# One GpSimd instruction for two neighbouring states in the selective scan of a conv-attention kernel

## The chip, the cores and the metric

The kernel runs on all 8 cores of one Trainium2 chip, as one program. The metric is the device time in microseconds (us) of the slowest core. Three runs of the kernel before gave 2269.41, 2272.29 and 2278.12 us, so the median is 2272.29 us.

## The reference, cut to what matters

Two layers are computed on an image of 2 x 256 x 48 x 48: a bidirectional selective scan (a Mamba branch forward, one on the flipped tokens), then attention with 128 heads of size 2 and a mixture of 8 experts. The change touches the selective scan alone:

```
def selective_scan(u, delta, A, Bm, Cm, D):
    dA = jnp.exp(jnp.einsum('bdl,dn->bldn', delta, A))
    dBu = jnp.einsum('bdl,bnl,bdl->bldn', delta, Bm, u)
    ...
    _, h = jax.lax.associative_scan(comb, (dA, dBu), axis=1)
    y = jnp.einsum('bldn,bnl->bdl', h, Cm)
    return y + D[None, :, None] * u
```

There are 512 channels d, 16 states n and 2304 tokens l for each image. Each state follows h(l) = dA(l) h(l-1) + dBu(l). At the end every state's row is multiplied by its row of C and the 16 states are summed.

## The kernel before, in words

Each core works for itself: it computes sorting, gates and the scan of its image, then its own share of the attention and of the experts. The stages follow one another (`sort_stage`, `gates_stage`, `scan_stage`, `project_stage`, `attention_stage`, `ffn_stage`); the next one begins when the scan is over.

`scan_stage` cuts the work into items. An item is one scan over 768 tokens on 128 partitions. The partitions hold 4 strips of 32 channels, one strip for each of 4 states, so that one item is 4 states of 32 channels. Four items (a quad, index `m`) cover the same 4 states for the 4 groups `g` of 32 channels of a channel tile. Four quads make the 16 items of a step, which is one tile of 128 channels; 4 steps make a row of 64 items (one direction `d` and one third `r` of the tokens); there are 6 rows, 3 forward and then 3 backward, 24 steps, 96 quads and 384 items (`LAST`). Item `n` passes through five hands:

- ScalarE (L1291) computes `decay`, the exponential, into a ring of 4 (`DECAYS`). In between it builds diagonal matrices for later rows (L1237), scaled copies (L1252), and keeps the last column of each h (L1267).
- TensorE makes the drive dBu in PSUM (`make_drive`). For three quads of four it is 24 small float32 products (L1180, 48 records), for the fourth 6 transposes (L1176). The drives have a ring of 3 (`DRIVES`): drive n waits until scan n-3 is done.
- VectorE runs the recurrence (L1349), `h` having a ring of 8 (`RING`). In rows with r > 0 it starts from the kept column (`s_carry` in the records), in rows with r = 0 from zero. In the backward half it also does one product with the gate for each step (L1336), after item 4 of the next step.
- GpSimd multiplies h with `crep`, the rows of C spread over the strips, into `hc`, a ring of 8 too (L1318). It waits for scan n, and every instruction counts `weighted` up by one.
- TensorE sums the states of a quad with 8 products (L1196, `sum_quad`). It waits for `weighted` of the whole quad.

TensorE's order is written out by hand: `sum_quad` of items 4k to 4k+3 stands behind drive 4k+7 (`LAG` = 4), and drive 4k+8 stands behind it. Within a step the skip term (L1208) stands behind drive 13, and the forward direction's result (L1215, backward half) behind drive 14. The SyncE queue carries all loads and stores of the stage in a fixed order too. A load of `crep` for the next row (L1080) waits there for `weighted`.

Of the kernel before, what the change touches and what calls it, by code (L numbers as in the profile page):

```python
# [9 lines left out]
ALU = mybir.AluOpType  # L10
ACT = mybir.ActivationFunctionType

P = 128
# [13 lines left out]
DT = INNER // P  # L27
# [885 lines left out]
QUAD = 4  # L913
# [6 lines left out]
def scan_stage(nc, w, u_dram, delta_dram, duT_dram, bT_dram, bc_dram, sz_dram, ydir_dram):  # L920
# [6 lines left out]
    with ExitStack() as ctx:  # L927
# [7 lines left out]
        SPAN = TOKENS // SPANS  # L935
# [5 lines left out]
        RING = 2 * QUAD  # L941
        DIRECTIONS = 2
        LAG = 4

        ITEMS = QUADS * QUAD
        STEPS = [(d, r, t) for d in range(DIRECTIONS) for r in range(SPANS) for t in range(DT)]
        ROWS_OF = [(d, r) for d in range(DIRECTIONS) for r in range(SPANS)]
        ROW_ITEMS = DT * ITEMS
        LAST = ITEMS * len(STEPS)
# [16 lines left out]
        h = sb("h", [P, RING, SPAN])  # L966
        hc = sb("hc", [P, RING, SPAN])
# [87 lines left out]
        def _(sp):  # L1055
# [17 lines left out]
            def load_rows(row, m):  # L1073
                d, r = ROWS_OF[row]
                if row:

                    sp.wait_ge(weighted, ROW_ITEMS * (row - 1) + ITEMS * (DT - 1) + QUAD * (m + 1))
                for s in range(QUAD):
                    n = QUAD * m + s
                    sp.dma_start(crep[STRIP * s:STRIP * (s + 1), m, :],  # L1080
                                 bc_dram[d, 1][n:n + 1, span(r)].broadcast_to([STRIP, SPAN])).then_inc(rows_in[m], 16)
# [69 lines left out]
        @block.tensor  # L1151
        def _(pe):
            def make_drive(n):
                q, o = divmod(n, ITEMS)
                row, t = divmod(q, DT)
                m, g = divmod(o, QUAD)
                if o == 0:
                    pe.wait_ge(duT_in[q % 3], 16 * (q // 3 + 1))
                if m == TURNED and g == 0 and q % 2 == 0:
                    pe.wait_ge(copied, BUILDS * (q // 2 + 1))  # L1160
                if t == 0 and g == 0 and m < TURNED:

                    if row == 0 and m == 0:
                        pe.wait_ge(diag_dve, BLOCKS)
                    elif row == 0 and m == 1:
                        pe.wait_ge(diag_act, BUILDS)
                    elif row == 0 and m == 2:
                        pe.wait_ge(diag_pool, BLOCKS)
                    else:
                        pe.wait_ge(diag_act, diagonals_through(row, m))  # L1170
                if n >= DRIVES:

                    pe.wait_ge(scanned, n - DRIVES + 1)
                for k in range(BLOCKS):
                    if m == TURNED:
                        last = nc.tensor.transpose(drive(n)[:, k * P:(k + 1) * P],  # L1176
                                                   scaled[:, k, q % 2, g, :, :].rearrange("p s c -> p (s c)"), ident[:, :])
                        continue
                    for s in range(QUAD):
                        last = nc.tensor.matmul(drive(n)[STRIP * s:STRIP * (s + 1), k * P:(k + 1) * P],  # L1180
                                                duT[:, q % 3, k, STRIP * g:STRIP * (g + 1)],
                                                diag[:, diag_slot(row, m), k, s, :], start=True, stop=True)
                last.then_inc(driven, 1)

            def sum_quad(quad):
                q, m = divmod(quad, QUADS)
                d, r, t = STEPS[q]
                if m == 0 and q:

                    pe.wait_ge(sums_read, q)  # L1190
                if quad == 0:
                    pe.wait_ge(consts_in, 32)
                pe.wait_ge(weighted, QUAD * (quad + 1))
                for c in range(2):
                    for g in range(QUAD):
                        last = nc.tensor.matmul(ps[STRIP * g:STRIP * (g + 1), c, 0:HALF],  # L1196
                                                strip_sum[:, :], hc[:, quad % 2 * QUAD + g, c * HALF:(c + 1) * HALF],
                                                start=(m == 0), stop=(m == QUADS - 1))
                last.then_inc(summed, 1)


            def add_skip(q):
                d, r, t = STEPS[q]
                if q == 0:
                    pe.wait_ge(skip_done, DT)
                pe.wait_ge(u_in, 16 * (q + 1))
                for c in range(2):
                    last = nc.tensor.matmul(ps[:, c, 0:HALF], skip[:, t, :], u[:, c * HALF:(c + 1) * HALF],  # L1208
                                            start=False, stop=False)
                last.then_inc(skipped, 1)  # L1210

            def add_forward(q):
                pe.wait_ge(forward_in, 16 * (q + 1 - len(STEPS) // 2))
                for c in range(2):
                    last = nc.tensor.matmul(ps[:, c, 0:HALF], ident[:, :], forward[:, ::-1][:, c * HALF:(c + 1) * HALF],  # L1215
                                            start=False, stop=False)
                last.then_inc(forwarded, 1)

            for n in range(LAST + LAG):
                if n < LAST:  # L1220
                    make_drive(n)
                    if n % ITEMS == SKIP_AT:
                        add_skip(n // ITEMS)
                    if n % ITEMS == FORWARD_AT and STEPS[n // ITEMS][0]:
                        add_forward(n // ITEMS)
                if n >= LAG and (n - LAG) % QUAD == QUAD - 1:
                    sum_quad((n - LAG) // QUAD)

# [74 lines left out]
        @block.gpsimd  # L1303
        def _(pool):
            pool.wait_ge(diag_dve, BLOCKS)
            for k in range(BLOCKS):
                build_block(pool, 2, k, diag_pool)
            for n in range(LAST):
                q, o = divmod(n, ITEMS)
                row, t = divmod(q, DT)  # L1310
                m, g = divmod(o, QUAD)
                if t == 0 and g == 0:
                    pool.wait_ge(rows_in[m], 16 * QUAD * (row + 1))
                if n >= RING:

                    pool.wait_ge(summed, n // QUAD - 1)
                pool.wait_ge(scanned, n + 1)
                pool.tensor_tensor(hc[:, n % RING, :], h[:, n % RING, :], crep[:, m, :], ALU.mult).then_inc(weighted, 1)  # L1318

        @block.vector  # L1320
        def _(dve):
            dve.wait_ge(rates_in, 32)
            dve.tensor_scalar(rates[:, :, :], rates[:, :, :], EXP_MAX, None, ALU.min).then_inc(rates_done, 1)
            dve.wait_ge(diag_in, 32)
            for k in range(BLOCKS):
                build_block(dve, 0, k, diag_dve)
                if k == 0:
                    dve.wait_ge(rates_done, EXPONENTIAL)
                    dve.tensor_scalar(rates[:, :, :], rates[:, :, :], -1.0, None, ALU.mult).then_inc(rates_done, 1)

            def multiply_gate(q):

                dve.wait_ge(summed, QUADS * (q + 1))
                dve.wait_ge(gate_in, 16 * (q + 1 - len(STEPS) // 2))
                dve.wait_ge(y_out, 16 * q)
                dve.tensor_tensor(halves(y[:, ::-1]), ps[:, 0:2, 0:HALF], halves(gate[:, ::-1]),  # L1336
                                  ALU.mult).then_inc(sums_read, 1)

            for n in range(LAST):
                q, o = divmod(n, ITEMS)  # L1340
                d, r, t = STEPS[q]
                dve.wait_ge(driven, n + 1)
                dve.wait_ge(decayed, n + 1)
                if n >= RING:

                    dve.wait_ge(weighted, n - RING + 1)
                    dve.wait_ge(carried, n // QUAD - 1)
                before = carry[:, t, o:o + 1] if r else 0.0
                dve.tensor_tensor_scan(h[:, n % RING, :], decay[:, n % DECAYS, :], drive(n), before,  # L1349
                                       ALU.mult, ALU.add).then_inc(scanned, 1)  # L1350
                if n == 0:
                    dve.wait_ge(consts_in, 32)
                    for tile in range(DT):
                        dve.tensor_scalar(skip[:, tile, :], ident[:, :], dcol[:, tile:tile + 1], None,
                                          ALU.mult).then_inc(skip_done, 1)
                if q and STEPS[q - 1][0] and o == GATE_AT:
                    multiply_gate(q - 1)
            multiply_gate(len(STEPS) - 1)
# [1053 lines left out]
```

## Time and profile before

| | us |
|---|---|
| median of three runs | 2272.29 |
| the profiled execution, whole | 2272.43 |
| its span (core 7, from first to last instruction) | 2270.4 |
| spans of the other cores | 2249.7 to 2262.2 |
| scan stage on core 7, first scan to last multiply | 565 to 1267 |
| GpSimd busy with L1318 | 687.7 |
| VectorE busy with L1349 | 440.5 + 213.8 |

The page gives busy time of each engine, then the idle time just ahead of a group of instructions and what ended it. The span is 2.0 us less than the time of the same execution. PE is TensorE's matmuls, PEld its weight loads, DVE VectorE, ACT ScalarE, POOL GpSimd, SPq the queue of SyncE. A busy time counts overlapping records once, so neighbouring instructions whose records overlap have a mean duration that is longer than their spacing.

### The profile page before, as it was taken

The numbers are of one execution on the slowest core, as the hardware profiler recorded it, in microseconds if no ns is written. First come the engines' busy times: TensorE is split into PE (matmuls) and PEld (weight loads), VectorE is DVE, ScalarE is ACT, GpSimd is POOL, SyncE is SP. The second block draws the span as 40 slices with busy tenths as digits, with TensorE's granted clock in tenths as the row PEclk, the third lists the DMA queues.
The fourth block names the chain that finished last, engine by engine and source line by source line (L and its number), as shares of the span: only waits on it lengthen the run. The fifth ranks groups of instructions, "written<-read, shape, count | busy, mean of one in ns | idle before, by whom it ended". The sixth has DMA issues, their size and how long they took to land. (4 is left out here: it accounts for less than half of the span.)

```text
span 2270.4 us, 71802 instructions; the slowest of 8 cores (2249.7 to 2270.4 us)
## 1 busy us (share of the span) xinstructions
PE 1910.2 (84%) x32388; PEld 1366.5 (60%) x32388; DVE 1321.2 (58%) x1285; ACT 1623.6 (72%) x2219; POOL 739.6 (33%) x415
## 2 busy tenths in 40 slices
PE   6589978763899999998999683888888888878998
PEld 4479944332777777777777571444444434438998
DVE  4577557796999999899999484100000000026765
ACT  4485446664998989897877155999999999962222
POOL 3000000000999999999999312000000000000000
PEclk7588998755999999999999895999999999998999
DMA  3000032334544444545453404000000000012220
GB/s 117 0 0 29 28 115 107 118 118 136 124 114 114 114 114 114 142 137 141 128 147 95 164 18 155 27 27 27 27 27 26 25 26 26 26 37 95 75 90 33
DMA packets 112002, 180.71 MB, mean 80 GB/s; under 512 B 16360, under 2 KB 75256, under 8 KB 109328
## 3 DMA queue, kind: packets, MB, share of 16 engines
q1 hardware_dynamic: 111696, 176.12, 26.2%
q8 instruction: 254, 4.16, 0.8%
q14 instruction: 52, 0.43, 0.1%
HBM read 122.24 MB, written 52.96 MB: 77 GB/s over the span
## 5 line engine op out<-in xcount | busy, mean ns | idle before, releaser
L1318 POOL TENSOR_TENSOR s_hc<-s_h,s_crep 128x768 f32<-128x768 f32 x384 | 687.7, 1870 | 11.5 <-DVE s_h L1349 11.4
L1929 ACT ACTIVATE s_probs<-s_ps 128x1536 f32<-128x1536 f32 (+1 forms) x512 | 616.8, 1410 | 11.7 <-PE s_ps L1985 10.9
L1349 DVE TENSOR_TENSOR_SCAN s_h<-s_decay,s_carry,s_ps 128x768 f32<-128x768 f32 x256 | 440.5, 1793 | 17.6 <-PE s_ps L1180 16.8
L1180 PE MATMUL s_ps<-s_diag,s_duT 128*32 128x128 f32 x13824 | 409.1, 275 | 37.8 <-issue 18.0
L1180 PEld LDWEIGHTS s_ps<-s_diag,s_duT 128*32 128x32 f32 x13824 | 389.7, 111 | 72.3 <-issue 57.6
L1291 ACT ACTIVATE s_decay<-s_delta,s_rates 128x768 f32<-128x768 f32 x384 | 357.1, 931 | 87.2 <-DVE s_h L1349 75.2
L2001 PE MATMUL s_ps<-s_probs,vaug 128*3 128x288 f32 (+7 forms) x6912 | 392.3, 337 | 0.0
L1953 DVE COPY s_y<-s_ps 128x288 f32<-128x288 f32 x64 | 29.3, 458 | 572.6 <-PE s_ps L2001 572.6
L1977 PEld LDWEIGHTS s_ps<-s_q,s_k 21*128 21x128 bf16 x3456 | 97.6, 93 | 284.6 <-ACT s_probs L1929 200.6
L1977 PE MATMUL s_ps<-s_q,s_k 21*128 21x288 bf16 (+8 forms) x3456 | 201.8, 251 | 79.7 <-ACT s_probs L1929 70.5
L1349 DVE TENSOR_TENSOR_SCAN s_h<-s_decay,s_ps 128x768 f32<-128x768 f32 x128 | 213.8, 1734 | 16.6 <-PE s_ps L1180 13.6
L1196 PE MATMUL s_ps<-s_hc,s_strip_sum 128*32 128x384 f32 x1536 | 149.2, 497 | 33.2 <-POOL s_hc L1318 31.5
L2001 PEld LDWEIGHTS s_ps<-s_probs,vaug 128*3 128x3 f32 x6912 | 120.9, 84 | 84.1 <-issue 1.9
L2222 ACT ACTIVATE s_hidden<-s_ps,s_b 128x576 f32<-128x576 f32 x64 | 47.4, 742 | 143.3 <-PE s_ps L2184 143.3
L279 PE MATMUL s_ps<-s_hat_parts,s_xn_high 128*128 128x384 f32 x432 | 119.4, 360 | 20.9 <-DVE s_hat_parts L519 20.9
L1237 ACT ACTIVATE s_diag<-s_ident,s_bT 128x128 f32<-128x128 f32 x384 | 129.1, 387 | 2.2 <-DMA s_bT<-bT 2.2
L1252 ACT ACTIVATE s_scaled<-s_duT,s_bT 128x256 f32<-128x256 f32 x288 | 127.4, 495 | 0.0
L1985 PE MATMUL s_ps<-s_eye,s_later 32*128 32x32 bf16 x2304 | 113.2, 176 | 0.0
L1196 PEld LDWEIGHTS s_ps<-s_hc,s_strip_sum 128*32 128x32 f32 x1536 | 51.5, 110 | 82.0 <-issue 42.5
L279 PEld LDWEIGHTS s_ps<-s_hat_parts,s_xn_high 128*128 128x128 f32 x432 | 83.7, 206 | 26.5 <-DVE s_hat_parts L519 15.2
L2184 PE MATMUL s_ps<-s_xsplit,expert_high 128*128 128x288 f32 x512 | 90.8, 300 | 1.0 <-ACT s_hidden L2222 1.0
L1049 POOL TENSOR_TENSOR s_diag<-s_ident,s_bT 128x512 f32<-128x512 f32 x6 | 6.0, 1040 | 254.1 <-DVE s_diag L1049 254.1
(236 smaller groups left out, 2657.2 us busy)
## 6 DMA issues: line engine op xcount, KB each, us to landing
s_delta<-delta SPq DMA_DIRECT2D x92, 384.0 KB, 4.6
expert_raw<-in_W_dram SPq DMA_DIRECT2D x16, 1024.0 KB, 7.5
s_k<-kparts SPq DMA_DIRECT2D x128, 81.0 KB
u<-s_u SPq DMA_DIRECT2D x8, 1152.0 KB, 4.6
delta<-s_big SPq DMA_DIRECT2D x8, 1152.0 KB, 4.4
duT<-xpad SPq DMA_DIRECT2D x16, 576.0 KB, 3.5
s_duT<-duT SPq DMA_DIRECT2D x24, 384.0 KB, 3.8
s_crep<-bc SPq DMA_DIRECT2D x96, 96.0 KB, 2.6
```

The costliest lines, as they stand in the source:

```text
L279: last = nc.tensor.matmul(ps[:, 2 * (t % 2) + a, 0:SORT_COLS], lhsT.bitcast(FP32R), rhs.bitcast(FP32R), start=(k == 0 and i == 0), stop=(k ...
L1180: last = nc.tensor.matmul(drive(n)[STRIP * s:STRIP * (s + 1), k * P:(k + 1) * P], duT[:, q % 3, k, STRIP * g:STRIP * (g + 1)], diag[:, dia ...
L1196: last = nc.tensor.matmul(ps[STRIP * g:STRIP * (g + 1), c, 0:HALF], strip_sum[:, :], hc[:, quad % 2 * QUAD + g, c * HALF:(c + 1) * HALF], ...
L1237: act.activation(diag[:, diag_slot(row, m), k, s, :], ident[:, :], ACT.Identity, scale=tokens_b(row)[:, k, n:n + 1]).then_inc(diag_act, 1)
L1252: act.activation(scaled[:, k, :, :, s, :], pair.rearrange("p j (g c) -> p j g c", g=QUAD), ACT.Identity, scale=tokens_b(q // DT)[:, k, n:n ...
L1291: act.activation(decay[:, n % DECAYS, :], delta[:, q % 2, g, :], ACT.Exp, scale=rates[:, d, rate:rate + 1]).then_inc(decayed, 1)
L1318: pool.tensor_tensor(hc[:, n % RING, :], h[:, n % RING, :], crep[:, m, :], ALU.mult).then_inc(weighted, 1)
L1349: dve.tensor_tensor_scan(h[:, n % RING, :], decay[:, n % DECAYS, :], drive(n), before, ALU.mult, ALU.add).then_inc(scanned, 1)
L1929: act.activation(probs[:, n % PROBS, :, 0:width], ps[:, at:at + UNIT_BANKS, 0:width], ACT.Exp, scale=HEAD_DIM ** -0.5).then_inc(probs_done, 1)
L1977: last = nc.tensor.matmul(ps[:, UNIT_BANKS * (n % 2) + b, c:c + cols], k[rows, s, kt * P:(kt + 1) * P], q[rows, s, q0:q0 + cols], start=Tr ...
L1985: last = nc.tensor.matmul(ps[:, UNIT_BANKS * (n % 2) + b, c:c + PICKED], later[rows, :], eye[rows, :], start=False, stop=True)
L2001: last = nc.tensor.matmul(ps[32 * i:32 * i + 3, Y_BANK + half, at:at + cols], vaug[:, GANG * gang + i, kt, :], probs[:, (gang * PER + m) % ...
```

## The change

Items n and n+1 (n even) are multiplied by one GpSimd instruction of 2 x 768 elements per partition in place of two of 768. The two slots of `h` and of `hc` are neighbours in the ring; the row of C is the same for both, and is read twice through a broadcast. `weighted` now counts pairs, so the four places that wait for it have their numbers divided by `PAIR`. GpSimd waits for the second of the two scans.

```diff
+        PAIR = 2
...
-                    sp.wait_ge(weighted, ROW_ITEMS * (row - 1) + ITEMS * (DT - 1) + QUAD * (m + 1))
+                    sp.wait_ge(weighted, (ROW_ITEMS * (row - 1) + ITEMS * (DT - 1) + QUAD * (m + 1)) // PAIR)
...
-                pe.wait_ge(weighted, QUAD * (quad + 1))
+                pe.wait_ge(weighted, QUAD // PAIR * (quad + 1))
...
-            for n in range(LAST):
+            for n in range(0, LAST, PAIR):
...
-                pool.wait_ge(scanned, n + 1)
-                pool.tensor_tensor(hc[:, n % RING, :], h[:, n % RING, :], crep[:, m, :], ALU.mult).then_inc(weighted, 1)
+                pool.wait_ge(scanned, n + PAIR)
+                slots = slice(n % RING, n % RING + PAIR)
+                pool.tensor_tensor(hc[:, slots, :], h[:, slots, :], crep[:, m:m + 1, :].broadcast_to([P, PAIR, SPAN]),
+                                   ALU.mult).then_inc(weighted, 1)
...
-                    dve.wait_ge(weighted, n - RING + 1)
+                    dve.wait_ge(weighted, (n - RING) // PAIR + 1)
```

## Rows read from the trace of the kernel before

**Rows 1.** The page, costliest groups: busy us, mean ns, idle before them.
```profile
L1318 POOL TENSOR_TENSOR s_hc<-s_h,s_crep 128x768 f32<-128x768 f32 x384 | 687.7, 1870 | 11.5 <-DVE s_h L1349 11.4
...
L1349 DVE TENSOR_TENSOR_SCAN s_h<-s_decay,s_carry,s_ps 128x768 f32<-128x768 f32 x256 | 440.5, 1793 | 17.6 <-PE s_ps L1180 16.8
...
L1349 DVE TENSOR_TENSOR_SCAN s_h<-s_decay,s_ps 128x768 f32<-128x768 f32 x128 | 213.8, 1734 | 16.6 <-PE s_ps L1180 13.6
```

**Rows 2.** Timeline of GpSimd, 566 to 900 us: start, length, instructions in one unbroken piece.
```profile
573.12 1.83 POOL L1318 TENSOR_TENSOR s_hc<-s_h,s_crep 128x768 f32<-128x768 f32 x1 [3.18 <-DVE s_h L1349]
...
599.76 300.77 POOL L1318 TENSOR_TENSOR s_hc<-s_h,s_crep 128x768 f32<-128x768 f32 x168
```

**Rows 3.** Timeline of VectorE, forward rows, where GpSimd never idles.
```profile
869.54 13.75 DVE L1349 TENSOR_TENSOR_SCAN s_h<-s_decay,s_carry,s_ps 128x768 f32<-128x768 f32 x8 [0.34 <-PE s_ps L1180]
883.73 6.93 DVE L1349 TENSOR_TENSOR_SCAN s_h<-s_decay,s_carry,s_ps 128x768 f32<-128x768 f32 x4 [0.45 <-PE s_ps L1180]
890.93 6.93 DVE L1349 TENSOR_TENSOR_SCAN s_h<-s_decay,s_carry,s_ps 128x768 f32<-128x768 f32 x4 [0.27 <-PE s_ps L1180]
```

**Rows 4.** Timeline of VectorE, backward rows: 16 scans without a gap between two gate products.
```profile
954.68 26.41 DVE L1349 TENSOR_TENSOR_SCAN s_h<-s_decay,s_ps 128x768 f32<-128x768 f32 x16
...
1215.54 0.94 DVE L1336 TENSOR_TENSOR s_y<-s_ps,s_gate 128x768 f32<-128x768 f32 x1
1216.39 27.39 DVE L1349 TENSOR_TENSOR_SCAN s_h<-s_decay,s_carry,s_ps 128x768 f32<-128x768 f32 x16
```

**Rows 5.** Timeline of TensorE around the first steps of row 2.
```profile
794.98 1.50 PE L1196 MATMUL s_ps<-s_hc,s_strip_sum 128*32 128x384 f32 x16 [1.55 <-POOL s_hc L1318]
796.29 5.42 PE L1180 MATMUL s_ps<-s_diag,s_duT 128*32 128x128 f32 x192
802.14 1.50 PE L1196 MATMUL s_ps<-s_hc,s_strip_sum 128*32 128x384 f32 x16 [0.43 <-POOL s_hc L1318]
...
810.39 1.17 PE L1180 MATMUL s_ps<-s_diag,s_duT 128*32 128x128 f32 x34 [2.40 <-issue]
```

**Rows 6.** Timeline of GpSimd in other stages: one large product, and products of 576.
```profile
34.60 19.97 POOL L422 TENSOR_TENSOR xpad<-xpad,s_gain_rows 128x4608 f32<-128x4608 f32 x2 [34.16 <-PE s_ps L227]
...
1342.21 1.40 POOL L1651 TENSOR_TENSOR s_square<-s_square 128x576 f32<-128x576 f32 x1 [74.86 <-ACT s_square L1623]
1343.57 2.52 POOL L1658 TENSOR_TENSOR s_rest<-s_planes,s_split 128x576 f32<-128x576 f32 x2
```

**Rows 7.** The line L422: shortest, median and longest of its two instructions, ns.
```profile
L422 POOL TENSOR_TENSOR xpad<-xpad,s_gain_rows x2: 9945/9946/9947, 34.6 to 44.6; 128x4608 f32<-128x4608 f32 x2
```

**Rows 8.** Timeline of TensorE and VectorE, scan 192 behind the sum that waited for GpSimd.
```profile
909.48 1.50 PE L1196 MATMUL s_ps<-s_hc,s_strip_sum 128*32 128x384 f32 x16 [1.54 <-POOL s_hc L1318]
...
912.35 6.69 DVE L1349 TENSOR_TENSOR_SCAN s_h<-s_decay,s_ps 128x768 f32<-128x768 f32 x4 [0.28 <-PE s_ps L1180]
```

**Rows 9.** Waits of VectorE for the drives, one line for each row of the scan (565:683, 683:798, 798:912, 912:1029, 1029:1146, 1146:1268): us, times, longest.
```profile
DVE s_h L1349 <- PE s_ps L1180: 6.3, 7, 3.0
...
DVE s_h L1349 <- PE s_ps L1180: 5.0, 11, 1.1
...
DVE s_h L1349 <- PE s_ps L1180: 4.5, 8, 1.4
...
DVE s_h L1349 <- PE s_ps L1180: 7.3, 9, 3.3
...
DVE s_h L1349 <- PE s_ps L1180: 5.3, 6, 1.5
...
DVE s_h L1349 <- PE s_ps L1180: 2.5, 1, 2.5
```

**Rows 10.** Timeline of VectorE: scans delayed by TensorE's own stalls, and two waits for GpSimd's sake.
```profile
698.44 1.81 DVE L1349 TENSOR_TENSOR_SCAN s_h<-s_decay,s_carry,s_ps 128x768 f32<-128x768 f32 x1 [0.79 <-PE s_ps L1180]
701.30 46.17 DVE L1349 TENSOR_TENSOR_SCAN s_h<-s_decay,s_carry,s_ps 128x768 f32<-128x768 f32 x27 [1.05 <-PE s_ps L1180]
...
811.72 1.82 DVE L1349 TENSOR_TENSOR_SCAN s_h<-s_decay,s_carry,s_ps 128x768 f32<-128x768 f32 x1 [1.41 <-PE s_ps L1180]
814.32 54.88 DVE L1349 TENSOR_TENSOR_SCAN s_h<-s_decay,s_carry,s_ps 128x768 f32<-128x768 f32 x32 [0.78 <-PE s_ps L1180]
```

**Rows 11.** Timeline of VectorE and TensorE at the end of the scan.
```profile
1244.54 18.86 DVE L1349 TENSOR_TENSOR_SCAN s_h<-s_decay,s_carry,s_ps 128x768 f32<-128x768 f32 x11
...
1267.41 2.79 PE L1196 MATMUL s_ps<-s_hc,s_strip_sum 128*32 128x384 f32 x16 [5.55 <-POOL s_hc L1318]
```

## The prediction

> **What bounds the kernel now.** I read the table of cores first: the cores do not wait for one another at the end, core 7 is the slowest (span 2270.4 us) and its scan stage is as long as that of the others give or take a few us, so what the scan gains on core 7 the kernel gains. Then the page's costliest groups [rows 1]. The multiply on GpSimd is the largest: 687.7 us busy and only 11.5 us idle ahead of it, in a stage of some 702 us. One would say that GpSimd bounds the stage alone. The same rows warn: VectorE's scans are busy for 440.5 + 213.8 = 654.3 us, to which 11 gate products of 0.85 us come (9 us), and idle 17.6 + 16.6 = 34.2 us. So of what GpSimd may give back, no more than those 34 us can be had, and only the part that GpSimd causes.
>
> The timelines give the pace of each. GpSimd: 168 multiplies in one piece of 300.77 us; less one record of 1.87 that is (300.77 - 1.87)/167 = 1.790 us each, 28.64 us for the 16 items of a step [rows 1, 2]. VectorE: 16 scans with a carried column in 27.39 us, and the next thing starts 0.1 us before their end, so 27.3 us a step; 16 scans from zero in 26.41 us, so 26.3; the gate product adds 0.85 (1215.54 to 1216.39) [rows 4]. TensorE: sum 1.31 us (794.98 to 796.29) and four drives 5.42 us are 6.73 us for a quad, or 26.9 a step if all quads were such [rows 5]. All three lie within 9% of each other, and that is what decides this case.
>
> **Who waits for whom.** In rows 0 to 3 (until 1049 us) GpSimd is packed. There VectorE idles a little every 4 or 8 scans, put down to TensorE's drive: 0.34, 0.45, 0.27 us [rows 3]. TensorE in turn had waited for GpSimd ahead of its sum: 1.55 and 0.43 us [rows 5]. From the start of such a sum to the scan it releases it is 912.35 - 909.48 = 2.87 us [rows 8]. So the loop is multiply, sum, drive, scan. In rows 4 and 5 the picture is another: with carried columns and the gate VectorE needs 27.3 + 0.85 = 28.15 us a step, GpSimd 28.64, and long stretches of VectorE have no gap at all [rows 4], while GpSimd only falls behind slowly.
>
> **Which idle time is GpSimd's.** The waits of VectorE for a drive, by row of the scan, are 6.3, 5.0, 4.5, 7.3, 5.3 and 2.5 us [rows 9]. Not all are due to GpSimd. TensorE stalls by itself at the start of most rows: 2.40 us in which it waited for nothing shown (810.39) [rows 5]. Such a stall shows on VectorE as 1.41 + 0.78 us, and in row 1 as 0.79 + 1.05 us [rows 10]. After it VectorE makes 27 and 32 scans without a gap, as it is then the late one. So by row: in row 0 the 3.0 us is the first scan's start, 3.3 stay; row 1 5.0 - 1.84 = 3.2; row 2 4.5 - 2.19 = 2.3; row 3 one stall of 3.3 and its echo (0.5 us, my estimate), 3.5 stay; in row 4 only what stands ahead of 1037 us, 1.1; in row 5 the single wait is a stall. Together 13.4 us are GpSimd's.
>
> **The change part by part.**
>
> *Removed: 384 multiplies of 768; added: 192 of 2x768.* What is saved is the fixed cost of one instruction in each pair. The trace has no 2x768. The nearest row above is L422 with 4608 elements, which also reads one operand through a broadcast of whole rows: 9.946 us [rows 7]. A multiply of 768 that nothing follows takes 1.83 [rows 2]. The slope is (9.946 - 1.83)/3840 = 2.11 ns an element. By it a lone pair takes 1.83 + 1.62 = 3.45 us, and the pace of packed pairs is 1.79 + 1.62 = 3.41 us against 3.58 for two of today: 0.17 us a pair, 27.3 us a step, 32 us of GpSimd's time over the stage. The nearest row below is the product of 576: from 1342.21 to the next start 1.36 us [rows 6]. From there to 1.79 at 768 the slope is 2.24 ns, a pair 3.51 us, 28.1 us a step, 13 us in all. If there is no fixed cost but 1.36/576 = 2.36 ns an element, a pair takes 3.63 us, 29.0 a step. So the bounds are -32 and +9 us of GpSimd's time. I take 3.41: the row of 4608 lies on the far side of 1536 and has the same kind of operand, and the row of 576 stands between instructions of another kind.
>
> For GpSimd the Trainium skill, GPSIMD Engine Reference, section 3.1, gives about 2.6 cycles an element of a two-input product at 1.2 GHz. By that an estimate of 2.17 ns an element comes out, close to the slope from the rows. The same page (section 2.1) says that the dispatcher costs one indirect call, tens of cycles, for each instruction, which speaks against the change: fewer instructions would save an estimated 0.04 us each, 8 us in all, where the rows give 32. That would be the second case below.
>
> *What is next.* At 27.3 us a step GpSimd is level with VectorE's carried scans (27.3) and above the scans from zero (26.3). So of row 0's 3.3 us only (28.64 - 27.3)/(28.64 - 26.3) = 57%, 1.9 us, come back. Row 3 also starts from zero but has gates in three of its steps (27.15): 2.8 of 3.5. Rows 1 and 2 give all, 3.2 + 2.3, row 4 1.1, row 5 nothing. Sum 11.3 us.
>
> *Moved: the multiply starts after the second scan of its pair.* Item 3 of a quad used to be weighted at the earliest 1.83 us after its scan, now 3.45. Count from the end of scan 3: the pair starts 0.07 later, ends at 3.52, the sum starts at 3.56, and scan 8 may start at 3.56 + 2.87 = 6.43. VectorE wants it at 4 x 1.707 = 6.83 with carry and 4 x 1.65 = 6.6 without. So 0.4 and 0.2 us are left, and steady running loses nothing. What is lost is slack: before, the sum could start when drive 7 was made, about 1.7 + 1.36 = 3.1 after scan 3, half a us earlier. A stall of TensorE therefore costs VectorE up to 0.4 us more where GpSimd was not behind; I count five of them at 0.4, 2 us back. This is bounded by nothing (the stall comes where TensorE is late anyway) and 13 us (each of the 32 quads of rows 4 and 5 loses 0.4).
>
> *The end.* The last scan ends at 1244.54 + 18.86 = 1263.40 and the last sum starts at 1267.41, 4.0 us later [rows 11]. A pair needs 3.56: 0.4 us gained, as GpSimd no longer lags there.
>
> *Waits renumbered.* VectorE's wait for a free slot of h is for a pair that was scanned 8 items earlier, 13 us ago, against at most 3.5 + 1.7 needed. What the SyncE queue waits with is the load of crep; it is released up to one item (1.7 us) later, and the stores and delta loads queued behind it with it. Their consumers are 8 or more items away, 14 us. Hidden, both; if that cover went, a late delta load would stop ScalarE and then VectorE by at most the same 1.7 us at five row starts, 8 us. The ring of hc is freed by quads as before. At the start the first pair waits for scan 1, when GpSimd idled 3.18 us for it anyway [rows 2].
>
> *Sum:* 11.3 - 2 + 0.4 = 9.7 us, about 10. The profiled execution took 2272.43 us (span 2270.4), practically the median of the runs (2272.29). Forecast 2272.4 - 10 = 2262 us. By bounds: 12 us with the slope of 4608 and no slack lost; with the slope of 576 and all 13 us of slack lost the kernel would be slower by 7.
>
> **The rivals.**
>
> *A, the instruction's own cost is small.* The pair takes 3.51 us. GpSimd stays the bound at 28.1 us a step; of the 1.34 us between 28.64 and 27.3 only 0.56 come back, 42% of 13.4 is 5.6, less 1 to 2 for slack: 4 us, 2268 us. For it the 576 rows, against it the 4608 rows. 22%.
>
> *B, more comes free than VectorE's gaps name.* Part of the stalls that I called TensorE's own (14 to 15 us of VectorE's 34) is a consequence of GpSimd, as crep loads and sums crowd where it is late; then 5 to 8 us more go: 16 us, 2256 us. For it: the stalls stand where crep is loaded. Against it: 2.40 us without any releaser [rows 5], which a semaphore of GpSimd would have named. 20%.
>
> *C, slower: the pair becomes a longer piece at the same price per element.* If the second row of the access costs as much as a new instruction, or the rate is 2.36 ns, a pair takes 3.63 us. Then GpSimd needs 29.0 us a step in all 24 steps, 9 us more than now, and in rows 4 and 5 it, no longer VectorE at 28.15, is the end: 2281 us. It decides from 3.58 us a pair on; a lone pair above 3.9 us would by its lateness alone (6.83 - 2.87 - 0.04) do the same. Against it: L422 reads rows through a broadcast at 9.946/4608 = 2.16 ns. 8%.
>
> The change can't fail to do what it says in count: the number of instructions is halved by the loop itself. That it does so and nothing is seen is case A with all slack lost.
>
> **How the numbers follow.** My case (gain of 7 to 13 us) has 50%, A 22%, B 20%, C 8%. The likeliest gives 2262 us. The range reaches from B's 2256 less its own scatter of two us, 2254, to A with its slack lost, 2272. A measurement of this kernel can tell 0.5%, 11.4 us, from no change. Faster by more than that are B and somewhat over a third of my own case: 38%. Within are the rest of it and A: 54%. Slower is C: 8%.
>
> **What the profile after would show.** A pair's spacing near 3.41 us (A: 3.51, C: above 3.58), and records of about 3.45 us. VectorE's idle ahead of L1349 falls from 34 to about 22 us; what stays are few, long waits at row starts, where TensorE shows stalls without a releaser. In forward rows the 0.24 to 0.5 us gaps every four scans are gone, and a step takes 27.3 us. GpSimd shows idle time, in rows 4 and 5 about 0.7 us a step. The last sum starts 3.6 us after the last scan. The prediction is wrong if the gaps every four scans stay while GpSimd idles: then the lateness of the pair, not its price, sets the loop.

## The result, and the profile after

The changed kernel takes 2266.94 us (median of 14 runs) against 2275.35 us for the kernel before beside it; the ratio is 0.9954, with a 95% interval of 0.9935 to 0.9973. That is 10.5 us less, 6 to 15 by the interval. Forecast were 10 us less. The ratio, its interval, the single runs named below and, for the halved single multiplies, the cores read leave out what ran at a lower clock of one half of the chip; the two medians do not, which is why they differ by 8 us and not by 10.

The page after, the lines that answer to [rows 1], and two of TensorE (busy us, mean ns, idle before them):

```profile
L1320 POOL TENSOR_TENSOR s_hc<-s_h,s_crep 128x1536 f32<-128x1536 f32 x192 | 662.0, 3498 | 34.5 <-DVE s_h L1352 34.3
...
L1352 DVE TENSOR_TENSOR_SCAN s_h<-s_decay,s_carry,s_ps 128x768 f32<-128x768 f32 x256 | 440.5, 1793 | 16.2 <-PE s_ps L1181 15.5
L1181 PE MATMUL s_ps<-s_diag,s_duT 128*32 128x128 f32 x13824 | 410.6, 277 | 43.2 <-issue 22.8
...
L1352 DVE TENSOR_TENSOR_SCAN s_h<-s_decay,s_ps 128x768 f32<-128x768 f32 x128 | 213.8, 1733 | 15.1 <-PE s_ps L1181 13.8
L1197 PE MATMUL s_ps<-s_hc,s_strip_sum 128*32 128x384 f32 x1536 | 151.0, 499 | 26.3 <-POOL s_hc L1320 24.8
```

GpSimd gives back 25.7 us of busy time and idles for 34.5 us instead of 11.5. VectorE's scans cost the same, and idle for 31.3 us on this core (core 3) against 34.2 on core 7 before. This core is the slowest because it began its scan late (at 565.8 us, where five of the others began before 557) and because TensorE stalled there for 22.8 us of "issue"; one core does not show the gain. So I took the stage on all 8 cores, from each core's first scan to the start of its last gate product, and the distance between the first scans of neighbouring rows (row 5: to the end of the last scan). These are means over the cores of one execution, in us. The scatter of the cores makes such a mean uncertain by 1 to 1.6 for the stage and by up to 0.7 for a row. Executions differ too: in eleven of the changed kernel the mean span of the eight cores lay between 2245.2 and 2256.2 us, in the profiled one at 2251.7. So stages of two kernels that differ by less than some 5 us are not told apart by this alone.

| kernel | row 0 | row 1 | row 2 | row 3 | row 4 | row 5 | stage | VectorE idle | TensorE "issue" |
|---|---|---|---|---|---|---|---|---|---|
| before | 118.2 | 114.6 | 114.5 | 116.8 | 116.7 | 114.5 | 702.1 | 29.9 | 16.2 |
| changed | 116.2 | 111.3 | 112.2 | 117.5 | 117.0 | 115.4 | 696.1 | 24.6 | 17.9 |
| forecast gain | 1.9 | 3.2 | 2.3 | 2.8 | 1.1 | 0 | | | |
| measured gain | 2.0 | 3.3 | 2.3 | -0.7 | -0.3 | -0.9 | 6.0 | | |

(TensorE "issue" is the idle time ahead of the drives that has no releaser.) The forward rows came out as forecast to 0.1 us, closer than such means can be trusted. All of the backward rows' gain is missing. In forward rows VectorE now runs for long stretches without a gap (timeline of VectorE, core 3, forward rows):

```profile
703.16 73.86 DVE L1352 TENSOR_TENSOR_SCAN s_h<-s_decay,s_carry,s_ps 128x768 f32<-128x768 f32 x43 [0.20 <-PE s_ps L1177]
...
811.13 82.41 DVE L1352 TENSOR_TENSOR_SCAN s_h<-s_decay,s_carry,s_ps 128x768 f32<-128x768 f32 x48 [1.24 <-PE s_ps L1181]
```

43 and 48 scans in one piece where [rows 3] has a gap every 4 or 8. GpSimd's pieces give the price of a pair (timeline of GpSimd, core 3, row 0, then row 3):

```profile
596.41 110.18 POOL L1320 TENSOR_TENSOR s_hc<-s_h,s_crep 128x1536 f32<-128x1536 f32 x32 [0.24 <-DVE s_h L1352]
...
953.12 27.59 POOL L1320 TENSOR_TENSOR s_hc<-s_h,s_crep 128x1536 f32<-128x1536 f32 x8 [0.49 <-DVE s_h L1352]
981.13 27.56 POOL L1320 TENSOR_TENSOR s_hc<-s_h,s_crep 128x1536 f32<-128x1536 f32 x8 [0.42 <-DVE s_h L1352]
1009.13 27.58 POOL L1320 TENSOR_TENSOR s_hc<-s_h,s_crep 128x1536 f32<-128x1536 f32 x8 [0.44 <-DVE s_h L1352]
```

(110.18 - 3.49)/31 = 3.44 us a pair against 2 x 1.790 = 3.58: 0.14 us saved, where 0.17 was forecast. In row 3 GpSimd is packed for the 8 pairs of a step and then idles 0.42 to 0.49 us: a step takes 28.0 us. VectorE over one such step, after the gate product:

```profile
951.23 18.18 DVE L1352 TENSOR_TENSOR_SCAN s_h<-s_decay,s_ps 128x768 f32<-128x768 f32 x11
969.83 6.69 DVE L1352 TENSOR_TENSOR_SCAN s_h<-s_decay,s_ps 128x768 f32<-128x768 f32 x4 [0.41 <-PE s_ps L1181]
976.73 1.75 DVE L1352 TENSOR_TENSOR_SCAN s_h<-s_decay,s_ps 128x768 f32<-128x768 f32 x1 [0.21 <-PE s_ps L1181]
978.40 0.93 DVE L1339 TENSOR_TENSOR s_y<-s_ps,s_gate 128x768 f32<-128x768 f32 x1
979.25 18.19 DVE L1352 TENSOR_TENSOR_SCAN s_h<-s_decay,s_ps 128x768 f32<-128x768 f32 x11
```

951.23 to 979.25 is 28.02 us; before, such a step could go through in 27.2 without a gap [rows 4]. And row 3 has a stall of TensorE (its timeline, then windows of core 3: length, busy us and count of PE, PEld, DVE, ACT, POOL, granted clock, DMA share, GB/s):

```profile
920.21 2.60 PE L1181 MATMUL s_ps<-s_diag,s_duT 128*32 128x128 f32 x86
927.31 4.94 PE L1181 MATMUL s_ps<-s_diag,s_duT 128*32 128x128 f32 x96 [4.50 <-issue]
```
```profile
919.00:923.00 4.00, 3.82 (x107) 3.03 (x101) 3.70 (x3) 4.00 (x10) 4.00 (x2) 1.00 1.02 245
923.00:927.00 4.00, 0.00 (x0) 0.00 (x0) 0.56 (x1) 2.60 (x5) 2.64 (x1) 0.73 1.08 233
927.00:931.00 4.00, 3.69 (x72) 3.41 (x76) 1.78 (x2) 0.80 (x1) 0.66 (x1) 0.50 0.16 57
```

TensorE executes nothing for 4.5 us and no semaphore released it. The DMA engines are full at that time. After it the granted clock is 0.50, that is 1.2 GHz. GpSimd, too, runs dry by it. That gives three suspects for the backward rows: the gate, TensorE's stalls, and the lateness of the pair that makes either of them bite.

### The profile page after: what moved, and what is told of

The parts are those of the page before. It is cut to its first block and busy times, and to the rows that moved or that the text cites. A ratio compares the mean times of both kernels' runs of the same rounds, so it can differ in the third digit from the quotient of the medians.

```text
span 2269.8 us, 71422 instructions; the slowest of 8 cores (2237.2 to 2269.8 us)
## 1 busy us (share of the span) xinstructions
PE 1914.7 (84%) x32388; PEld 1369.5 (60%) x32388; DVE 1321.8 (58%) x1285; ACT 1621.8 (71%) x2219; POOL 713.9 (31%) x223
## 3 DMA queue, kind: packets, MB, share of 16 engines
q8 instruction: 254, 4.16, 0.8%
## 5 line engine op out<-in xcount | busy, mean ns | idle before, releaser
L1320 POOL TENSOR_TENSOR s_hc<-s_h,s_crep 128x1536 f32<-128x1536 f32 x192 | 662.0, 3498 | 34.5 <-DVE s_h L1352 34.3
L1932 ACT ACTIVATE s_probs<-s_ps 128x1536 f32<-128x1536 f32 (+1 forms) x512 | 616.5, 1410 | 11.8 <-PE s_ps L1988 11.7
L1352 DVE TENSOR_TENSOR_SCAN s_h<-s_decay,s_carry,s_ps 128x768 f32<-128x768 f32 x256 | 440.5, 1793 | 16.2 <-PE s_ps L1181 15.5
L1181 PE MATMUL s_ps<-s_diag,s_duT 128*32 128x128 f32 x13824 | 410.6, 277 | 43.2 <-issue 22.8
L1181 PEld LDWEIGHTS s_ps<-s_diag,s_duT 128*32 128x32 f32 x13824 | 394.3, 112 | 74.0 <-issue 66.3
L1352 DVE TENSOR_TENSOR_SCAN s_h<-s_decay,s_ps 128x768 f32<-128x768 f32 x128 | 213.8, 1733 | 15.1 <-PE s_ps L1181 13.8
L1988 PEld LDWEIGHTS s_ps<-s_eye,s_later 32*128 32x128 bf16 x2304 | 84.6, 92 | 6.4
```

Of the source, the lines that this page charges most:

```text
L1320: pool.tensor_tensor(hc[:, slots, :], h[:, slots, :], crep[:, m:m + 1, :].broadcast_to([P, PAIR, SPAN]), ALU.mult).then_inc(weighted, 1)
L1932: act.activation(probs[:, n % PROBS, :, 0:width], ps[:, at:at + UNIT_BANKS, 0:width], ACT.Exp, scale=HEAD_DIM ** -0.5).then_inc(probs_done, 1)
L1988: last = nc.tensor.matmul(ps[:, UNIT_BANKS * (n % 2) + b, c:c + PICKED], later[rows, :], eye[rows, :], start=False, stop=True)
```

## The experiments

**Lateness without its saving.** The kernel before, with GpSimd's wait moved to the second scan of each pair.

```diff
-                pool.wait_ge(scanned, n + 1)
+                pool.wait_ge(scanned, n - n % 2 + 2)
```

> The kernel before (single multiplies of 768), but the even item of a pair also waits for the scan of the odd one: the lateness of the pair without its saving. From the first scan to the last gate product the kernel before takes 702.1 us (mean over the 8 cores of its profiled execution), the changed one 696.1. My theory (the pair wins by its price, lateness costs about 2 us where TensorE stalls): GpSimd stays packed at 1.79 us an item, stage 702 to 706 us, kernel 0 to 5 us slower than before. Rival (lateness eats a large part of the saving): stage 710 us or more, kernel 8 us slower or more.

Stage 713.0 us, 10.9 more than before; rows 120.4, 115.3, 115.2, 119.8, 117.6, 117.4. The kernel took 2283.15 us in one run, against 2265.69 to 2272.96 of the kernel before beside it. The rival is right and my 2 us for lateness were too few. The groups of GpSimd on core 3, this kernel, then the kernel before on the same core:

```profile
L1318 POOL TENSOR_TENSOR s_hc<-s_h,s_crep 128x768 f32<-128x768 f32 x384 | 688.4, 1841 | 26.2 <-DVE s_h L1349 25.3
```
```profile
L1318 POOL TENSOR_TENSOR s_hc<-s_h,s_crep 128x768 f32<-128x768 f32 x384 | 687.5, 1839 | 6.3 <-DVE s_h L1349 6.2
```

The work is the same, the idle time is what was added. Over the cores it rose from 8.3 to 18.8 us. The rows that lose are 0 (the start), 3 and 5.

**GpSimd made cheap, with and without pairs.** Each multiply covers half of the tokens.

```diff
+            pool.memset(hc[:, :, HALF:SPAN], 0.0)
...
-                pool.tensor_tensor(hc[:, slots, :], h[:, slots, :], crep[:, m:m + 1, :].broadcast_to([P, PAIR, SPAN]),
+                pool.tensor_tensor(hc[:, slots, 0:HALF], h[:, slots, 0:HALF], crep[:, m:m + 1, 0:HALF].broadcast_to([P, PAIR, HALF]),
```

> The changed kernel, but each multiply covers only the first 384 of its 768 tokens (the rest of hc is zero, so y lacks these terms): 2x384 elements, about 1.8 us a pair, and the pair is late by 1.8 us instead of 3.45. It asks what any further saving on GpSimd could bring. My theory (VectorE's pace and TensorE's own stalls are the bound now): only the steps that start from zero gain, 27.5 us to 26.3 in seven of them, and some slack comes back; stage 696 to 686 us, kernel 8 to 10 us faster than the changed one. Rival (GpSimd is still behind the stalls too): VectorE's idle time goes from 24.6 us to under 10, stage 680 us or less.

Ratio to the kernel before 0.9917 (0.9886 to 0.9949); stage 685.8 us, rows 114.0, 109.5, 111.0, 115.7, 115.5, 115.3. That is my number: 10.3 us below the changed kernel, and VectorE still idle for 18.9 us. It was wrong on the place, though. I expected the rows from zero alone to gain; rows 0 and 3 did (2.2 and 1.8), but rows 1, 2 and 4 gained 1.2 to 1.8 as well, and row 5 nothing. Rows 3 to 5 stay above 115 us even here, so what holds them is not GpSimd's price.

The same without pairs (384 multiplies of 384):

> The kernel before with each multiply over the first 384 tokens only (the rest of hc zero, y lacks these terms): no pairing, no lateness, about 0.97 us an item on GpSimd. Against the run with halved pairs it prices the pairing alone where GpSimd is no bound. My theory: within 2 us of the halved pairs, stage 684 to 688 us. Rival (lateness matters by itself): 5 us or more shorter than the halved pairs.

Ratio 0.9920 (0.9891 to 0.9949), no different from 0.9917. On cores 4 to 7 the stage was 688.7 us, against 682.8 on the same cores with pairs; TensorE's issue time there was 24 and 19 us. The stage is not within the 2 us that I expected, but it is the single multiplies that are longer, by no more than the extra issue time and the scatter explain. Where GpSimd has 300 us to spare, no cost of the pair by itself is seen.

**The sum one drive later.**

```diff
-        LAG = 4
+        LAG = 5
```

> The changed kernel with the sum of a quad standing one drive later in TensorE's order (LAG 5), so that drive 4k+8 no longer waits for the pair. If the pair's lateness costs 2 us at TensorE's stalls, as I forecast, they come back: stage 692 to 696 us, kernel 0 to 4 us faster than the changed one. Rival (lateness takes most of the saving): stage 690 us or less. Third possibility: the sum then delays the gate product of the backward steps, which waits for it after item 4, and the stage is longer by up to 12 x 0.5 us.

Stage 693.8 us, ratio 0.9975 (0.9959 to 0.9991), where the changed kernel has 0.9954. The stage lies 2.3 us below, within what two such means differ by; the kernel's time does not confirm any gain. The stage is where I expected it, and the rival's 690 us did not come, but an effect of a few us either way stays open.

**The gate moved out of the pair.**

```diff
-        READ_AT, GATE_AT = 6, 4
+        READ_AT, GATE_AT = 6, 5
```

> The changed kernel with VectorE's gate product of the backward steps after item 5 in place of item 4, so that it no longer stands between the two scans of one pair. In the changed kernel GpSimd idles 0.4 to 0.5 us once a backward step, behind the gate, and row 3 (first backward row) takes 117.5 us a core against 116.8 before, though 2.8 us of gain were forecast. My theory (the pair, ready only with its second scan, runs GpSimd dry at the gate, and GpSimd has no spare time to catch up): row 3 falls by 1.5 to 2 us and rows 4 and 5 by 0 to 1 each; stage from 696.1 to about 693 us. Rival (row 3 lost its gain to TensorE's own stalls, which fell longer in that execution): GpSimd's idle time only moves, rows 3 to 5 unchanged.

Rows 116.1, 111.6, 112.1, 115.1, 115.3, 114.1: the forward rows, which have no gate, are unchanged (by 0.1 to 0.3 us), rows 3, 4 and 5 fall by 2.4, 1.7 and 1.3. Stage 690.7 us; ratio 0.9944 (0.9925 to 0.9964), which is not told apart from 0.9954. The direction and place are as expected, the size is 5.4 us where 3 were expected. Steps of row 3 that no stall touches show what the gate's place is worth (timeline of GpSimd, core 3):

```profile
938.31 27.60 POOL L1320 TENSOR_TENSOR s_hc<-s_h,s_crep 128x1536 f32<-128x1536 f32 x8 [0.29 <-DVE s_h L1352]
966.18 27.57 POOL L1320 TENSOR_TENSOR s_hc<-s_h,s_crep 128x1536 f32<-128x1536 f32 x8 [0.28 <-DVE s_h L1352]
```

938.31 to 966.18 is 27.87 us, in place of 28.0. GpSimd still idles once a step, for 0.28 us in place of 0.42 to 0.49. That is 0.15 us a step, 2 us at most in the 12 backward steps. The rest of the 5.4 us is not shown to be the gate's: TensorE's issue time in rows 3 to 5 was 11.2 us a core here and 14.0 in the changed kernel, and two executions differ by a few us anyway.

**The stalls: less DMA.** The changed kernel without the delta loads from the third step on.

```diff
             def load_delta(q, s, groups=slice(0, QUAD)):
...
+                if q >= 2:
+                    return
...
-                    act.wait_ge(delta_in[q % 2], 16 * QUAD * (q // 2 + 1))
+                    act.wait_ge(delta_in[q % 2], 16 * QUAD)
```

> The changed kernel without the loads of delta from the third step on (the exponentials read the first two steps' values over and over, so y is not the reference's). It takes 1536 KB a step off the DMA engines, which are busy for 0.9 to 1.05 of the time where TensorE stalls without a releaser. Theory (these stalls come with crowded DMA engines, as TensorE's instructions arrive by DMA too): TensorE's idle time put down to issue ahead of the drives falls from 17.9 us a core to under 8, VectorE's idle time from 24.6 to about 12, stage 684 us. Rival (the stalls are GpSimd's doing, through its late sums): both stay as they are, stage 694 to 698 us.

The groups of TensorE on core 3:

```profile
L1183 PE MATMUL s_ps<-s_diag,s_duT 128*32 128x128 f32 x13824 | 398.7, 274 | 19.1 <-DVE s_diag L1050 14.1 <-DVE s_h L1354 3.7 <-issue 1.1
```

1.1 us of "issue" where the changed kernel had 22.8; over the cores 0.5 against 17.9. VectorE idles 10.1 us, the stage takes 679.3 us, and the rows are 115.4, 110.2, 110.4, 111.4, 112.7, 112.7. So the stalls come with the load on the DMA engines. In row 3, with the stalls gone, GpSimd's idle time at the gate is still there (timeline of GpSimd, core 3):

```profile
970.99 27.55 POOL L1322 TENSOR_TENSOR s_hc<-s_h,s_crep 128x1536 f32<-128x1536 f32 x8 [0.41 <-DVE s_h L1354]
998.98 27.57 POOL L1322 TENSOR_TENSOR s_hc<-s_h,s_crep 128x1536 f32<-128x1536 f32 x8 [0.45 <-DVE s_h L1354]
```

What comes late is TensorE's own instructions. The page of the changed kernel lists an instruction queue among the DMA queues (q8, 254 packets, 4.16 MB, so 16 KB each). These are the DMA queues of core 3 (packets, MB, share of 16 engines) around the stop of 4.5 us, from 917 to 924.2 us and from 924.2 to 927.3 us:

```profile
q1 hardware_dynamic: 739, 1.72, 97.6%
q14 instruction: 1, 0.01, 0.5%
```
```profile
q1 hardware_dynamic: 761, 0.66, 104.2%
q8 instruction: 1, 0.02, 3.1%
```

For 7 us no packet of q8 moves. One starts at 924.32 us, 8.65 us after the one before it (4.8 is the median in the stage), and lands at 925.84; TensorE runs again at 927.31, 1.5 us later. The DMA records show the same for all 53 stops of 1 us and more ahead of a drive on the eight cores: each ends 1.2 to 1.7 us after a packet of q8 landed. So do the 48 of the kernel before. Of the drives' instructions in general only 9% start at that distance from a packet. How full the DMA engines are says less: during these stops their share was anything from 0 to 1.07, and of 285 stretches of 2 us with a share above 0.9 only 30 had a stop.

**Four rows in one instruction.**

```diff
-        PAIR = 2
+        PAIR = 4
```

> The changed kernel with PAIR = 4: one multiply of 4x768 for a quad. A test of the arithmetic of lateness. A lone pair measured 3.46 us and 3.44 packed, a single 1.83 and 1.79, so four rows should take 3.46 + 2 x 1.65 = 6.8 us. The multiply can start 0.07 us after scan 3, the sum 0.04 us after it, scan 8 then 2.87 us after the sum: 9.8 us from the end of scan 3 to the start of scan 8, where VectorE would want it after 6.8. So a quad takes 9.8 us if nothing else gives, the stage 96 x 9.8 = 940 us, the kernel about 2510 us. Rival (the rings of 8 for h and hc and the 3 drives hide such a delay): stage within 30 us of 696, since GpSimd's own work gets less.

Stage 877.7 us, kernel 2448.82 us: 182 us longer than with pairs, where I expected 244 and the rival under 30. Timeline of VectorE and GpSimd (core 4):

```profile
750.62 13.75 DVE L1352 TENSOR_TENSOR_SCAN s_h<-s_decay,s_carry,s_ps 128x768 f32<-128x768 f32 x8 [5.52 <-PE s_ps L1181]
768.91 13.74 DVE L1352 TENSOR_TENSOR_SCAN s_h<-s_decay,s_carry,s_ps 128x768 f32<-128x768 f32 x8 [4.54 <-PE s_ps L1181]
```
```profile
757.69 13.55 POOL L1320 TENSOR_TENSOR s_hc<-s_h,s_crep 128x3072 f32<-128x3072 f32 x2 [5.71 <-DVE s_h L1352]
775.98 13.53 POOL L1320 TENSOR_TENSOR s_hc<-s_h,s_crep 128x3072 f32<-128x3072 f32 x2 [4.74 <-DVE s_h L1352]
```

The loop goes over two quads, not one: eight scans, one wait. GpSimd works for 13.6 us and then waits for 5, and so does VectorE. My arithmetic had the price right (6.73 us, 6.8 expected) and the loop wrong: while the first quad is multiplied and summed, the second is scanned and ready already. From the start of a multiply to the start of the next but one it is 6.73 us for the multiply, 2.87 to the first scan released, 6.83 for four scans and 0.07: 16.5 us for two quads. 18.3 were measured (757.69 to 775.98). The sum, at 2.79 us in place of 1.50, runs at the lower clock after its wait (0.53 granted from 764 to 767 us), and from it to the scan (764.56 to 768.91) are 4.35 us in place of 2.87; that is 1.5 of the 1.8 us.

The same count for the other forms, from the start of a sum to that of the next but one, shows what is left over in two quads. Single: 2.87 + 1.71 + 0.07 + 4 x 1.79 = 11.8, while GpSimd needs 8 x 1.79 = 14.3: 2.5 us to spare. Single but late: 13.5, 0.8 to spare. Pair: 2.87 + 3.41 + 0.07 + 2 x 3.44 = 13.2 of 13.8: 0.5 to spare. With the gate's 0.85 us between its two scans a pair lacks 0.3, and GpSimd idles once in a step: 0.42 to 0.49 us in row 3, so the count is short by 0.1 to 0.2.

**The stalls: the same loads, spread.**

```diff
-                    if o in (2, 4, 6, 8) and 1 <= q < len(STEPS) - 1:
-                        load_delta(q + 1, o // 2 - 1)
-                    if o == 10 and 1 <= q < len(STEPS) - 2:
+                    if o in (1, 4, 7, 11) and 1 <= q < len(STEPS) - 1:
+                        load_delta(q + 1, (1, 4, 7, 11).index(o))
+                    if o == 9 and 1 <= q < len(STEPS) - 2:
...
```

> The changed kernel with the loads of a step spread over the SyncE queue: delta at items 1, 4, 7 and 11 in place of 2, 4, 6 and 8, duT at 9, the store at 8, the forward result at 6, the gate at 13. The same bytes, less crowded. Theory (crowded DMA engines make TensorE stall): its idle time put down to issue falls from 17.9 us a core by 3 to 8, stage 688 to 693 us. Rival (the amount of loads, not their crowding, or something else): unchanged, 694 to 698 us. A third outcome is longer, if delta or the gate comes too late: then ScalarE or VectorE waits for a DMA.

Stage 685.8 us, issue time 11.2 us a core, rows 115.9, 111.4, 111.2, 113.2, 113.8, 113.9. The bytes are the same, so crowding is at least part of the cause; 11.2 us of stalls remain. The stage fell by 10.3 us, more than the 3 to 8 that I expected. Two runs gave 2258.78 and 2274.89 us, too far apart for a statement on the whole kernel; in the profiled one two cores, the slowest among them, began the scan some 20 us after the others.

**The pair's worth with and without stalls.** The kernel before without the delta loads, then the same with the late wait.

> The kernel before without the loads of delta from the third step on (y is not the reference's), to compare with the changed kernel treated alike (stage 679.3 us, TensorE's idle time put down to issue 0.5 us a core, GpSimd idle 10.7 to 14.0 us). With TensorE's stalls gone the price of the pair stands alone. My theory (the pair's saving is full where no stall spends its slack): GpSimd packed at 1.79 us, stage 694 to 697 us, 15 to 18 us more than with pairs, though the same two kernels with all their loads differ by 6.0 us (702.1 and 696.1). Rival (the 6 us is all that the pair is worth): stage 684 to 687 us.

> The same, single multiplies without the delta loads, and the even item also waits for the odd one's scan. With all loads this wait made the stage 10.9 us longer (713.0 against 702.1). Theory (lateness costs only what TensorE's stalls and the start take from a slack that is smaller by one scan): 2 to 4 us longer than the run without the wait, of which about 2 at the start. Rival (lateness costs at each quad or at each gate, stalls or not): 8 us or more longer.

Timeline of GpSimd: single multiplies, then single and late (core 7 of each):

```profile
577.17 665.69 POOL L1320 TENSOR_TENSOR s_hc<-s_h,s_crep 128x768 f32<-128x768 f32 x372 [0.25 <-DVE s_h L1351]
```
```profile
570.19 376.08 POOL L1320 TENSOR_TENSOR s_hc<-s_h,s_crep 128x768 f32<-128x768 f32 x210 [0.30 <-DVE s_h L1351]
...
1062.11 28.68 POOL L1320 TENSOR_TENSOR s_hc<-s_h,s_crep 128x768 f32<-128x768 f32 x16 [0.29 <-DVE s_h L1351]
1091.09 28.65 POOL L1320 TENSOR_TENSOR s_hc<-s_h,s_crep 128x768 f32<-128x768 f32 x16 [0.29 <-DVE s_h L1351]
```

372 single multiplies without one gap, even over the gates; with the late wait a gap of 0.29 us at each gate. The stages:

| stage, us | all loads | no delta loads |
|---|---|---|
| single (before) | 702.1 | 697.2 |
| single, late | 713.0 | 702.0 |
| pair | 696.1 | 679.3 |

Without stalls the pair is worth 17.9 us, with them 6.0. The stalls cost the kernel before 4.9 us and the changed one 16.8. By row, without the delta loads:

| kernel | row 0 | row 1 | row 2 | row 3 | row 4 | row 5 |
|---|---|---|---|---|---|---|
| single | 117.4 | 114.5 | 114.5 | 114.6 | 114.6 | 114.5 |
| pair | 115.4 | 110.2 | 110.4 | 111.4 | 112.7 | 112.7 |

Here the backward rows gain 3.2, 1.9 and 1.8 us, more than the 2.8, 1.1 and 0 of the forecast. So it is the stalls that take this gain away, and not the gate. With all loads TensorE's issue time in rows 3 to 5 is 14.0 us a core in the changed kernel, and these rows are 13.1 us longer than without the delta loads. In the kernel before it is 12.7 us, and the rows are 4.3 us longer. Lateness alone costs 4.8 us without stalls: in rows 3 to 5 (0.6, 1.4, 1.1) and at the start (1.5), more than the 2 to 4 I expected, since I had left the gate out again. With stalls it costs 10.9.

**Spread loads for single multiplies.**

> The kernel before with the spread loads (delta at items 1, 4, 7, 11; duT 9; store 8; forward 6; gate 13). With pairs the spreading shortened the stage by 10.3 us (696.1 to 685.8), TensorE's issue time from 17.9 to 11.1 us. Theory (GpSimd with singles is packed and its backlog hides most stalls): the stage falls by only 2 to 5 us, to 697 to 700. Rival (stalls cost the same with singles): 690 to 693 us.

Stage 698.4 us, 3.7 less than before; ratio 0.9979 (0.9955 to 1.0003). As expected: where GpSimd is the bound, removing stalls brings little. With the loads spread the pair is worth 12.6 us of the stage (698.4 to 685.8).

**All three: pairs, spread loads, gate after item 5.**

> Pairs, spread loads and the gate product after item 5, all three. Theory: the gate's 5.4 us and the spreading's 10.3 us overlap in part, as both make up for stalls: stage 681 to 684 us, against 702.1 before, so kernel 18 to 21 us faster than before, ratio 0.991 to 0.992. Rival (both remove the same idle time of VectorE): stage 685 to 686 us as with the spreading alone.

Ratio to the kernel before 0.9914 (0.9889 to 0.9939), seven runs between 2254.68 and 2264.23 us. It has the lowest ratio of all kernels here that leave nothing out, some 9 us below the changed kernel's (the intervals just overlap). The stage in the profiled execution is 688.7 us, above both my range and the 685.8 of spreading alone, with more issue time (13.1 us a core against 11.2). The order of these two stages is within the scatter. What the gate adds to the spreading stays open.

## Why the prediction was right, and where not

*The bound.* Right: GpSimd in rows 0 to 3, not alone, and VectorE's 34 us of idle time as the ceiling. Cheaper multiplies still (the halved ones) bring the stage from 702.1 only to 685.8.

*The price of the pair.* 3.44 us a pair, between my 3.41 and the 3.51 of case A, and near the former. The slope between 768 and 1536 is (3.44 - 1.79)/768 = 2.15 ns an element, and the fixed part 0.14 us. The Trainium skill (GPSIMD Engine Reference, section 3.1) has about 2.6 cycles an element, by my estimate 2.17 ns at 1.2 GHz; the trace agrees. For the dispatch of an instruction it speaks of tens of cycles (section 2.1), of which I had made 0.04 us; the 0.14 us that a pair saves are more than three times that. Case C fell with it.

*Which idle time is GpSimd's.* Right for the forward rows: 7.4 us forecast and 7.6 measured, where the scatter of the cores alone is 0.8, so that the closeness is luck.

*The slack.* This is the step that failed. The term "five of them at 0.4, 2 us back" was mis-sized: by the table above the stalls cost 12 us more with pairs than without (16.8 against 4.9). I measured slack where VectorE wants its next scan, and not where GpSimd wants its next pair. There it falls from 2.5 to 0.5 us in two quads, so that of 14.0 us of stalls in the backward rows 13.1 are passed on, where single multiplies passed on 4.3 of 12.7. These rows were to gain 3.9 us and lost 1.9.

*The gate.* "Row 3 also starts from zero but has gates in three of its steps (27.15): 2.8 of 3.5" took the gate for a relief of GpSimd. For a pair the gate stands between its two scans, and GpSimd, which needs 27.5 us a step, loses 0.45 us each time: a step of row 3 takes 28.0 us. This error is small, 1.4 us in the three steps, and it does not explain the missing gain: without the delta loads row 3 pays the same 0.45 us and gains 3.2 us all the same. With the gate moved behind item 5 a step takes 27.87 us.

*Why the total came out all the same.* In part by luck. The stage gained 6.0 us in the profiled execution where my sum was 9.7; the kernel's 10.5 us are measured over many executions, with an interval of 6 to 15 us, and the 9.7 lies in its middle and the 6.0 at its edge. How the 10.5 us divide among the rows is not shown, as each stage was traced in one execution only. My sum was too high by the stalls, and too low for rows 4 and 5, where 1.1 us was forecast and 3.7 are there without the delta loads. VectorE's idle time was to fall by 12 us and fell by 5.3 (29.9 to 24.6).

*The end and the renumbered waits.* The last scan ends 3.7 us before the last sum (1261.7 to 1265.4 on core 3), 3.6 forecast, 4.0 before [rows 11]. No new wait for a crep or delta load appeared: ScalarE waits for the first delta loads at the start of the stage, 7.1 us a core before and after.

*Rival B*, that the stalls are GpSimd's doing, fell: the delta loads make them, and they were not fewer with pairs.

## What to carry to other kernels

Merging two instructions saves the fixed part of one (0.14 us here) and makes the first half wait for the second; count the second effect around the whole loop, at the engine that does the merged work, with everything that can stand between the two inputs. An engine with a backlog hides the stalls of others. Make it faster and these stalls surface: here 18 us of saving became 6, and 12.6 with the loads spread. Small extra work of a feeding engine costs less behind a complete group than inside one, though here only 0.15 us a step.

## What the runs showed of the hardware

TensorE stopped for 1.0 to 4.5 us with no semaphore to wait for, 53 times on the eight cores of the changed kernel and 48 times before. Each stop ended 1.2 to 1.7 us after a packet of 16 KB of the instruction queue q8 had landed. With the loads spread there were 19 such stops, and without 1536 KB of loads a step there was one. After the 4.5 us stop the granted clock was at its lower level, 0.50, for the next 4 us (72 matmuls in them, 107 in the 4 us ahead of the stop), so a stall costs twice. With PAIR = 4 the sum behind a wait of 3.42 us took 2.79 us instead of 1.50, at a granted clock of 0.53.

GpSimd's price for float32 products is linear over 1, 2 and 4 rows of 768 with a row broadcast as second operand: records of 1.83, 3.46 and 6.73 us.
